# Another order of all steps, and other masked units, in a four-layer attention kernel on one core

## The chip, the core and the metric

The kernel runs on one core of a Trainium2 chip. The metric is the device time of one execution in microseconds (us), lower is better. TensorE is PE here, VectorE DVE, ScalarE ACT, GpSimd POOL, and SyncE, which issues the transfers, SP.

## The reference, cut to what matters

For each of 16 batch elements of 256 tokens x 256 features, a decoder block (masked self attention, cross attention, ReLU MLP) is followed by three cross attention blocks on the same context. All attention has 16 heads of 16 features. In the second block attention is limited to a window of 64 tokens to each side.

```
for b in 16 batches:
  x = ln(x + attn(x, x, mask_self))                  # "self"
  x = ln(x + attn(x, ctx, mask_cross)); x = ln(x + mlp(x))   # "cross"
  q = ln(x); x = q + attn(q, ln(ctx))                # "l1"
  a = attn(x, ctx, window 128); g = silu([a, x] @ Wg + bg)
  x = rms(a * g + x * (1 - g)); x = x - mean(x, tokens)      # "l2"
  x = x + attn(ln(x), ln(ctx)); x = x + gelu_mlp(ln(x))      # "l3"

attn: softmax(where(mask == 0, -large, q k^T) * scale) v, then @ Wo + bo
```

## The kernel before, in words

**Work.** The work of each batch and layer is cut into named steps: `q` and `keys` (projections), `qsplit`, `ksplit`, `qcopy`, `kcopy` (cut into high and low pieces, which SP copies into the stacks that the scores are computed from), `max0` to `max7`, `pieces`, `turn`, `exp0` to `exp7`, `weigh0` to `weigh3`, `out0`, `out1`, `mix0`, `mix1`, `outT`, `proj`, and norms (`ln`, `lnb`), transposes (`lnT`) and MLP steps (`hid0` to `hid3`, `hid_out`). There are 3,938 steps, 2,588 of which have work on PE.

**A unit.** The 16 heads of a layer are eight units of two heads. One unit fills two of the eight PSUM banks, one for each head. In step `max u` PE computes the scores of the unit (line 1399, four matmuls, two on each half of the array's rows) and DVE takes the negated row maxima. After four units POOL cuts the maxima into two pieces (lines 922 and 924), PE turns them (`turn`, line 1548), ACT copies the result (line 1009) and SP puts it under the queries with two transfers (line 759). In step `exp u` PE computes the transposed scores with the maximum taken off (line 1423), and ACT takes the exponential into one of four buffers (line 1002). `weigh g` multiplies the probabilities of two units with the values (line 1461; for l2 1464 to 1472), as 16 or 24 matmuls that stand side by side on quarters of the array's columns; `out` copies the sums (lines 1013, 1016), `mix` transposes them (line 1583) and DVE divides (lines 1263, 1265).

**Masks.** self, cross and l2 have one, in four ways, chosen for each unit by tables of bits (one word for each batch, one bit for each unit):

- on PE: `mask_unit` (line 1377) adds the mask into the two banks with four bfloat16 matmuls of 512 columns (384 for l2) ahead of the scores;
- primed (`PRIMED`): a step `pre` or `prx` before it, in which ACT copies the mask into the two banks (line 987); PE then adds the scores to it;
- added (`ADDED_L2`, max units only): PE writes bare scores, and DVE adds the mask and reduces in one instruction for each 256 (192) columns, four a unit, each with an accumulator read (line 1229), where otherwise two reductions do (line 1234). In self and cross each max unit that isn't primed is added;
- capped (`CAPPED`, exp units of l2 only): bare scores and exponentials, and DVE takes the minimum of the probabilities and a mask (line 1244), two instructions a unit.

**Order.** One list, `SCHEDULE`, sets the order of all steps. Each engine's program walks through it and issues what the step has for that engine, so each of the five queues is in the order of the list; an engine that waits in one step holds back its later ones. `ORDER` is a string of one character for each step, which names the lane that the next step is taken from. A batch has three lanes: `CHAIN` (with all max, exp, weigh and turn steps in a fixed order), `BESIDE` (loads and keys) and `PRIMES`; one more lane holds the setup. `place_banks` walks through the same list and gives each use of a bank the one that was left earliest. About three batches are under way at a time. Buffers: eight banks, four of probabilities (`PROB_BUFS`), two query stacks, three key stacks.

```
banks[i] = PSUM [128, 2, 256]; a unit fills two of the 8 banks
for step in SCHEDULE: pe: scores(step); act: exp(step); dve: maxima(step) ...
```

Of the kernel before, what the change touches and what calls it, by code (L numbers as in the profile page):

```python
# [1767 lines left out]
```

How the kernel before makes its waits and increments, by code:

```python
        def wait_free(eng, use):  # L587
            bank, n = HOMES[use]
            if n:
                before = USERS[bank][n - 1]
                if is_out(before):
                    eng.wait_ge(out_taken, OUT_NO.upto(before))
                elif is_split(before):
                    if before[2] == "q":
                        eng.wait_ge(query_low, QSPLIT_NO.upto(before[:2] + ("qsplit",)))
                    else:
                        eng.wait_ge(key_low, KSPLIT_NO.upto(before[:2] + ("ksplit",)))
                elif not is_unit(before):
                    eng.wait_ge(emptied[bank], emptyings(before))
                elif reader(before[0])[2][:3] == "max":
                    eng.wait_ge(maxed, T * MAX_NO.place[reader(before[0])] + before[1] + 1)
                else:
                    eng.wait_ge(exped, T * EXP_NO.place[reader(before[0])] + before[1] + 1)
            return banks[bank]
# [1 line left out]
        def unit_to_fill(pe, key, half):  # L607
            before = primer(key)
            if before is None:
                return wait_free(pe, (key, half)), filled_[HOMES[key, half][0]]
            pe.wait_ge(primed, T * PRIME_NO.place[before] + half + 1)
            bank = HOMES[before, half][0]
            return banks[bank], filled_[bank]
# [1 line left out]
        def wait_full_unit(eng, key, half):  # L616
            use = primer(key) or key, half
            bank = HOMES[use][0]
            eng.wait_ge(filled_[bank], fills(use))
            return banks[bank]
```

## Time and profile before

| | |
|---|---|
| median of 3 runs | 2433.91 us (2431.28 to 2435.63) |
| profiled execution | 2435.93 us, span 2434.1 us |
| mean granted clock of PE | 0.953 of full speed |
| busy PE, DVE, ACT, POOL | 2192.0, 1545.7, 1338.6, 434.0 us |
| instructions of DVE | 4541 |
| transfers | 160.75 MB, mean 66 GB/s |

The span runs from the first to the last instruction. Busy times of engines are the union of their instructions; in the groups of PE matmuls overlap, as the next starts before the last has drained, so a group's time is more than what it takes from PE.

### The profile page before, as it was taken

The numbers are of one execution on the slowest core, as the hardware profiler recorded it, in microseconds if no ns is written. First come the engines' busy times: TensorE is split into PE (matmuls) and PEld (weight loads), VectorE is DVE, ScalarE is ACT, GpSimd is POOL, SyncE is SP. The second block draws the span as 40 slices with busy tenths as digits, with TensorE's granted clock in tenths as the row PEclk, the third lists the DMA queues.
The fourth block names the chain that finished last, engine by engine and source line by source line (L and its number), as shares of the span: only waits on it lengthen the run. The fifth ranks groups of instructions, "written<-read, shape, count | busy, mean of one in ns | idle before, by whom it ended". The sixth has DMA issues, their size and how long they took to land.

```text
span 2434.1 us, 52047 instructions
## 1 busy us (share of the span) xinstructions
PE 2192.0 (90%) x18389; PEld 1577.8 (65%) x18389; DVE 1545.7 (64%) x4541; ACT 1338.6 (55%) x2752; POOL 434.0 (18%) x800
## 2 busy tenths in 40 slices
PE   6899999989998998999989899999999899998966
PEld 3566777656676675676767566766667576765644
DVE  5566677666657657566775767666756767576432
ACT  4454556666554656646464565555575654654522
POOL 3121012221102122111112222111222111121000
PEclk7799999989999999999999999999999999999987
DMA  7322132222211133212121322212222221211100
GB/s 225 99 66 72 46 80 67 78 73 59 72 50 56 36 103 86 58 47 64 49 59 53 106 78 71 54 46 57 75 65 84 73 59 41 57 56 51 43 15 12
DMA packets 163133, 160.75 MB, mean 66 GB/s; under 512 B 17984, under 2 KB 161600, under 8 KB 161856
## 3 DMA queue, kind: packets, MB, share of 16 engines
q1 hardware_dynamic: 162880, 157.41, 23.2%
q8 instruction: 154, 2.52, 0.4%
q14 instruction: 99, 0.81, 0.1%
HBM read 35.71 MB, written 4.19 MB: 16 GB/s over the span
## 4 chain that ended last, share of the span: by engine, by line
PE 51%; issue 21%; ACT 9%; DVE 6%; SPq 4%; POOL 4%; DMA 3%; POOLq 1%; DVEq 1%; ACTq 0%
PE bank L1366 15%; PE bank L1356 11%; ACT probs L1002 6%; PE bank L1461 5%; PE bank L1399 4%; PE bank L1423 4%; PE bank L1377 3%; SPq L745 3%; PE bank L1347 3%; DVE neg_max L1234 2%; PE bank L1583 2%; DVE bank L1229 2%; DMA query_stack<-max_rows 2%; POOL rstd L844 1%; POOL resid L854 1%
## 5 line engine op out<-in xcount | busy, mean ns | idle before, releaser
L1002 ACT ACTIVATE probs<-bank 128x512 f32<-128x512 f32 (+1 forms) x1280 | 645.7, 586 | 301.3 <-PE bank L1423 296.8
L1234 DVE TENSOR_REDUCE neg_max<-bank 128x2 f32<-128x512 f32 (+1 forms) x788 | 473.5, 658 | 163.1 <-PE bank L1399 160.4
L1366 PE MATMUL bank<-par,hidden_t 128*128 128x256 f32 x1792 | 433.8, 393 | 9.1 <-ACT hidden_t L936 6.0
L1366 PEld LDWEIGHTS bank<-par,hidden_t 128*128 128x128 f32 x1792 | 338.5, 194 | 71.3 <-ACT hidden_t L936 12.6
L1229 DVE CUSTOM_DVE_ANT_0 bank<-bank,neg 128x256 f32<-128x256 f32 x764 | 298.3, 459 | 91.0 <-PE bank L1399 90.1
L1356 PE MATMUL bank<-tok_t,par 128*128 128x256 f32 x1408 | 344.8, 395 | 4.2 <-ACT tok_t L936 2.9
L1461 PE MATMUL bank<-probs,values 128*17 128x256 f32 x4096 | 280.1, 399 | 21.7 <-ACT probs L1002 19.5
L1356 PEld LDWEIGHTS bank<-tok_t,par 128*128 128x128 f32 x1408 | 264.4, 195 | 50.9 <-ACT tok_t L936 6.0
L1399 PE MATMUL bank<-key_stack,query_stack 48*128 48x256 f32 x2048 | 235.3, 324 | 68.2 <-issue 20.2
L1423 PE MATMUL bank<-query_stack,key_stack 50*128 50x256 f32 x2048 | 270.7, 351 | 28.0 <-DMA query_stack<-max_rows 18.1
L1399 PEld LDWEIGHTS bank<-key_stack,query_stack 48*128 48x128 f32 x2048 | 159.9, 195 | 152.3 <-issue 94.7
L1423 PEld LDWEIGHTS bank<-query_stack,key_stack 50*128 50x128 f32 x2048 | 180.3, 195 | 118.5 <-issue 36.4
L922 POOL CAST max_pieces<-neg_max 128x16 fp32r<-128x16 f32 x160 | 36.0, 225 | 949.6 <-DVE neg_max L1234 592.3
L1461 PEld LDWEIGHTS bank<-probs,values 128*17 128x17 f32 x4096 | 100.3, 99 | 139.7 <-ACT probs L1002 47.8
L1044 ACT ACTIVATE hidden_t<-bank,par 128x256 f32<-128x256 f32 x256 | 107.0, 471 | 142.6 <-PE bank L1356 142.4
L1229 DVE DVE_READ_ACCUMULATOR2_ANT neg_max<- 128x1 f32 x984 | 138.6, 141 | 0.0
L1112 DVE TENSOR_TENSOR summed<-bank,resid 128x512 f32<-128x512 f32 x64 | 44.2, 690 | 121.1 <-PE bank L1366 120.8
L1009 ACT CAST max_rows<-bank 16x256 fp32r<-16x256 f32 x160 | 57.4, 358 | 108.4 <-PE bank L1548 106.3
L936 ACT COPY tok_t<-bank 128x512 f32<-128x512 f32 x96 | 56.9, 594 | 100.8 <-PE bank L1347 100.1
L1377 PE MATMUL bank<-neg_turned,ident_b 64*128 64x512 bf16 x462 | 94.0, 400 | 19.9 <-DMA query_stack<-max_rows 6.0
L1265 DVE TENSOR_TENSOR hidden_t<-bank,recip 128x256 f32<-128x256 f32 x160 | 100.6, 629 | 13.0 <-issue 1.3
L1583 PE MATMUL bank<-ident,hidden_t 128*128 128x128 f32 x640 | 96.5, 286 | 5.6 <-ACT hidden_t L1016 4.5
(165 smaller groups left out, 3037.0 us busy)
## 6 DMA issues: line engine op xcount, KB each, us to landing
query_stack<-query_pieces SPq DMA_DIRECT2D x480, 128.0 KB, 3.0
key_stack<-key_pieces SPq DMA_DIRECT2D x384, 128.0 KB, 3.1
query_stack<-max_rows SPq DMA_DIRECT2D x320, 8.0 KB
tok_t<-in_x_features SPq DMA_DIRECT2D x16, 256.0 KB, 2.8
m_in<-in_mask_self SPq DMA_DIRECT2D x16, 256.0 KB, 3.4
x_in<-in_x SPq DMA_DIRECT2D x16, 256.0 KB, 3.2
c_in<-in_ctx SPq DMA_DIRECT2D x16, 256.0 KB, 2.8
ctx_t<-in_ctx_features SPq DMA_DIRECT2D x16, 256.0 KB, 3.0
```

Source lines behind the costliest of these rows:

```text
L1002: a_.activation(probs[:, n % PROB_BUFS, i, :, 0:width(l)], bank[:, :, 0:width(l)], ACT.Exp, scale=SCALE[l]).then_inc(exped, 1)
L1044: last = a_.activation(hidden_buffer(b, l)[:, f, :], bank[:, k, :], func, bias=pv(bias)[:, f:f + 1])
L1229: last = v.tensor_tensor_reduce(bank[:, t, 0:k], bank[:, t, 0:k], mask_for_max(b, l)[:, t, 0:k], -1.0, LARGEST, ALU.add, ALU.min, neg_max[ ...
L1234: v.tensor_reduce(neg_max[:, n % HALVES, :, i, h], bank[:, :, 0:k], AX.X, ALU.max, negate=True).then_inc(maxed, 1)
L1265: v.tensor_tensor(out_tok(b, l)[:, t, :].rearrange("p (c d h) -> p h c d", c=C, h=HC), slots[:, :, 0:HD].rearrange("p (h c) d -> p h c d", ...
L1356: last = pe.matmul(bank[:, k, :], pv(weight, C)[:, c, column + k * P:column + (k + 1) * P], src[:, c, :], start=(k == 0 and c == 0), stop= ...
L1366: last = pe.matmul(bank[:, t, :], src[:, t * P:(t + 1) * P], weight, start=(t == 0 and n == 0), stop=(n == len(parts) - 1), skip_group_che ...
L1377: pe.matmul(unit[i][0][:, :, 0:n], identity[part(i, PART), :], mask[part(i, PART), :, 0:n], start=mask is masked, stop=False, skip_group_c ...
L1399: last = pe.matmul(bank[:, t, 0:n], queries[part(i, ROWS), u, t * P:(t + 1) * P], keys[part(i, ROWS), 0 if l == "l2" else u, columns(l, t) ...
L1423: last = pe.matmul(bank[:, k, 0:n], keys[part(i, MAX_ROWS), 0 if l == "l2" else u, k * P:(k + 1) * P], queries[part(i, MAX_ROWS), u, colum ...
L1461: last = pe.matmul(dst, values[b % SLOTS][:, k, head_in(NJ * g + j), :], p, start=(k == 0 and g % 2 == 0), stop=(k == T - 1), skip_group_c ...
L1583: last = pe.transpose(flatten(bank[:])[:, g * P:(g + 1) * P], out_t(b, l)[:, g, t * P:(t + 1) * P], ident)
```

## The change

The order string, its lanes and the tables of the masks are replaced. `ORDER` now has two characters for each step (kind of lane and batch), and a batch has seven lanes: `CHAIN` with only the max steps left in it of those of the units, in rising order, `BESIDE`, and one each for turning, exponentials, weighing, the copies ahead of max units and those ahead of exp units. `ADDED` is now a table for all three masked layers. The list has 3,924 steps, 14 fewer, all of them `pre` or `prx`. Nothing below `SCHEDULE` differs: the instructions of each step, buffers, waits and the placing of banks are the same code. The strings are cut here after their first lines:

```diff
--- before.py
+++ after.py
@@ -90,79 +90,66 @@
 MASKS = 2
 NEGS = 3
 
-ADDED_L2 = (
-        "11111111 00100000 00000000 11010010 00000000 01000001 00100011 11001011 "
-        "11000010 01111010 01000000 01110100 11111100 01110111 10001010 00001111")
+ADDED = {
+    "self": (
+        "10000001 11111111 11111111 11111111 11111110 11111111 11100111 11111111 "
+        "11111111 11111111 11111111 11111111 11111111 11111111 11111111 11111111"),
+    "cross": (
+        "00001111 11111111 11101011 11111111 11111111 11001111 11111111 10100111 "
+        "11011111 11111111 11111111 11111111 11111111 11111111 01100111 11110111"),
+    "l2": (
+        "11111111 00111111 00110110 11101111 00010110 10011111 01110101 11110111 "
+        "11111110 11111010 11010000 11110000 11111111 11111111 10111010 00000111"),
+}
 CAPPED = (
-    "00001010 00000000 00001111 00000110 10100000 10101000 00100000 11100000 "
-    "00101001 10101001 10000000 00000000 00101001 10101000 00101000 10101001"
-)
+    "00000011 00000000 01101111 00000110 11100100 11101110 11100000 11100000 "
+    "11111101 11101001 10101000 10000000 11111101 11101100 00000000 10110110")
 PRIMED = {
     ("self", "max"): (
-        "01010011 00011100 00000111 00000101 00000000 00000000 00000111 00010011 "
-        "00010010 00000001 00000000 00000000 00000000 00010111 00001010 00000000"),
+        "01111110 00000000 00000000 00000000 00000001 00000000 00011000 00000000 "
+        "00000000 00000000 00000000 00000000 00000000 00000000 00000000 00000000"),
+    ("self", "exp"): (
+        "00100000 00010000 00011110 00001000 00001000 00011110 00001100 00001000 "
+        "00000010 00000000 00000111 00000100 00001100 00001000 11101000 00000000"),
     ("cross", "max"): (
-        "10111000 01000010 00000000 01011110 11100001 10000000 10010100 10001000 "
-        "10001100 00000001 00001001 00000011 10111000 00000000 10001001 00001001"),
+        "11110000 00000000 00010100 00000000 00000000 00110000 00000000 01011000 "
+        "00100000 00000000 00000000 00000000 00000000 00000000 10011000 00001000"),
+    ("cross", "exp"): (
+        "10001000 10000000 00001000 11011000 11111100 00001000 11111110 10000000 "
+        "11001010 01001000 00011000 00101000 10001000 00000000 11111000 00001000"),
     ("l2", "max"): (
-        "00000000 00001100 00011110 00101101 11000000 10011110 01000000 00110100 "
-        "00001001 00000000 00000000 00000000 00000011 00001000 01010000 00000000"),
-    ("self", "exp"): (
-        "10000000 00000100 00000000 00000000 11001000 10010000 10000000 01000001 "
-        "00000000 00001000 00001111 00001000 00000101 00000000 10000000 00100000"),
-    ("cross", "exp"): (
-        "00000000 10000000 00000000 00000000 00000000 00000000 00000000 00000000 "
-        "00000000 00000000 00000000 10000000 00000000 00000000 11000000 10000000"),
+        "00000000 00000000 00000000 00010000 00000000 01100000 10000000 00001000 "
+        "00000000 00000000 00000000 00000000 00000000 00000000 01000000 11000000"),
     ("l2", "exp"): (
-        "00000000 00000000 00000000 10000000 00000000 01000000 00000000 00000000 "
-        "11010000 00000000 00000000 10000000 10000000 00000000 00000000 00000000"),
+        "11100000 00100000 00000000 01000000 00001000 00000000 00000000 00010000 "
+        "00000000 00000000 01000000 00000000 00000000 00000000 10000000 00001000"),
 }
 CHAIN = (
-    "self.loadxt self.ksplit self.kcopy0 self.kcopy1 self.q self.qsplit self.qcopy0 self.qcopy1 "
-    "self.maskt self.max0 self.max2 self.max1 self.max3 self.pieces0 self.max4 self.turn0 self.max6 "
-    "self.max5 self.max7 self.pieces1 self.exp0 self.exp3 self.exp1 self.turn1 self.exp2 self.weigh0 "
...
+    "self.loadxt self.ksplit self.kcopy0 self.kcopy1 self.q self.qsplit self.qcopy0 self.qcopy1 self.maskt "
+    "self.max0 self.max1 self.max2 self.max3 self.max4 self.max5 self.max6 self.max7 self.values self.mix1 "
+    "self.mix0 self.outT self.proj self.ln self.lnb self.lnT cross.q cross.qsplit cross.qcopy0 cross.qcopy1 "
...
 )
 BESIDE = (
     "self.loadc self.loadct self.loadx self.loadm self.inputs self.loadm2 self.ctxln l2.keys l2.ksplit "
-    "l2.kcopy0 l2.kcopy1 self.negc self.ctxlnb self.ctxnT cross.ksplit cross.kcopy0 cross.kcopy1 "
-    "l1.keys l1.ksplit l1.kcopy0 l1.kcopy1 l3.keys l3.ksplit l3.kcopy0 l3.kcopy1 "
-    ""
+    "l2.kcopy0 l2.kcopy1 self.negc self.ctxlnb self.ctxnT cross.ksplit cross.kcopy0 cross.kcopy1 l1.keys "
+    "l1.ksplit l1.kcopy0 l1.kcopy1 l3.keys l3.ksplit l3.kcopy0 l3.kcopy1 "
 )
-
-
-PRIMES = (
-    "self.pre1 self.pre3 self.pre4 self.pre6 self.pre5 self.pre7 self.prx0 self.prx3 self.prx1 self.prx2 "
-    "self.prx4 self.prx5 self.prx7 self.prx6 cross.pre0 cross.pre2 cross.pre1 cross.pre3 cross.pre4 cross.pre5 "
-    "cross.pre7 cross.pre6 cross.prx0 cross.prx1 l2.pre0 l2.pre1 l2.pre2 l2.pre3 l2.pre4 l2.pre5 l2.pre7 "
-    "l2.pre6 l2.prx0 l2.prx1 l2.prx3 "
-)
-
-
-def chain_steps():
-
-    return [tuple(step.split(".")) for step in CHAIN.split()]
-
-
-def beside_steps():
-    return [tuple(step.split(".")) for step in BESIDE.split()]
+TURNING = [f"{l}.{step}" for l in LAYERS for step in ("pieces0", "turn0", "pieces1", "turn1")]
+EXPONENTIALS = [f"{l}.exp{u}" for l in LAYERS for u in range(H // 2)]
+WEIGHING = [f"{l}.{step}" for l in LAYERS for step in ("weigh0", "weigh1", "out0", "weigh2", "weigh3", "out1")]
+PRIMES = [f"{l}.pre{u}" for l in HAS_MASK for u in range(H // 2)]
+EXP_PRIMES = [f"{l}.prx{u}" for l in HAS_MASK for u in range(H // 2)]
+LANES = {"c": CHAIN.split(), "b": BESIDE.split(), "t": TURNING, "e": EXPONENTIALS, "w": WEIGHING, "p": PRIMES,
+         "x": EXP_PRIMES}
 
 
 SETUP_STEPS = (
@@ -170,56 +157,86 @@
     "row_l1 turn_bo bg wg par8 "
 ).split()
 ORDER = (
-    "s0s0sAA000A00AA0AA0QQAAs0ABBAQ00QB1s0QR20000A0QB01011Q00B01AQ011Q01SRS0AQss10As0000B0B11A01Q0RsA01s1"
...
+    "c0c0ssb0b0b0c0c0c0ssssb0c0b0c0c0p0c0b1b0b1b0c1p0b0b0b0p0ssb0c0b1c0c0b0ssc0b1p0c1c0t0p0p0c1c0t0c1c0c1"
...
 )
-LANES = "0123456789abcdefABCDEFGHIJKLMNOPsQRSTUVWXYZghijkl"
-
-
-def prime_steps():
-    return [tuple(step.split(".")) for step in PRIMES.split()]
 
 
 def primes(b, l, step):
@@ -231,9 +248,7 @@
 def added(key):
 
     b, l, step = key
-    if step[:3] != "max" or primes(b, l, step):
-        return False
-    return l in ("self", "cross") or l == "l2" and ADDED_L2.split()[b][int(step[3:])] == "1"
+    return step[:3] == "max" and l in HAS_MASK and ADDED[l].split()[b][int(step[3:])] == "1"
 
 
 def capped(key):
@@ -252,11 +267,12 @@
 
 def schedule():
 
-    lanes = [(b, steps) for steps in (chain_steps(), beside_steps()) for b in range(B)]
-    lanes += [(B, [("setup", step) for step in SETUP_STEPS])]
-    lanes += [(b, prime_steps()) for b in range(B)]
-    left = {c: (b, iter(steps)) for c, (b, steps) in zip(LANES, lanes)}
-    return [key for key in [(left[c][0],) + next(left[c][1]) for c in ORDER] if runs(key)]
+    left = {"ss": iter([(B, "setup", step) for step in SETUP_STEPS])}
+    for kind, steps in LANES.items():
+        for b in range(B):
+            keys = [(b,) + tuple(step.split(".")) for step in steps]
+            left[kind + f"{b:x}"] = iter([key for key in keys if runs(key)])
+    return [next(left[ORDER[n:n + 2]]) for n in range(0, len(ORDER), 2)]
 
 
 SCHEDULE = schedule()
```

## Rows read from the trace of the kernel before

**Rows 1.** The page, part 1: busy us, share of span, instructions.

```profile
PE 2192.0 (90%) x18389; PEld 1577.8 (65%) x18389; DVE 1545.7 (64%) x4541; ACT 1338.6 (55%) x2752; POOL 434.0 (18%) x800
```

**Rows 2.** The page, part 4: the chain that ended last, by engine.

```profile
PE 51%; issue 21%; ACT 9%; DVE 6%; SPq 4%; POOL 4%; DMA 3%; POOLq 1%; DVEq 1%; ACTq 0%
```

**Rows 3.** Busy time in four stretches: length, engines (instructions), granted clock, DMA share, GB/s.

```profile
0.00:122.00 122.00, 90.17 (x644) 58.50 (x645) 68.60 (x230) 58.84 (x113) 33.97 (x53) 0.76 0.57 162
122.00:1217.00 1095.00, 1017.28 (x8653) 734.28 (x8652) 722.41 (x2080) 623.29 (x1296) 194.28 (x363) 0.97 0.23 65
1217.00:2312.00 1095.00, 1006.88 (x8580) 728.68 (x8579) 716.78 (x2132) 626.06 (x1281) 197.90 (x368) 0.98 0.22 63
2312.00:2434.00 122.00, 77.63 (x516) 56.30 (x515) 37.89 (x101) 30.44 (x63) 7.88 (x17) 0.76 0.05 14
```

**Rows 4.** Timeline of PE, 612 to 620 us: start, duration, line, tiles, count.

```profile
615.38 0.39 PE L1377 MATMUL bank<-neg_turned,ident_b 64*128 64x512 bf16 x2
...
616.15 1.99 PE L1366 MATMUL bank<-par,hidden_t 128*128 128x256 f32 x8
618.08 0.39 PE L1377 MATMUL bank<-neg_turned,ident_b 64*128 64x512 bf16 x2
...
618.77 0.39 PE L1377 MATMUL bank<-neg_turned,ident_b 64*128 64x512 bf16 x2
```

**Rows 5.** Timeline of PE: units without a mask, and l2 with and without.

```profile
411.95 0.50 PE L1399 MATMUL bank<-key_stack,query_stack 48*128 48x256 f32 x4
...
625.51 0.98 PE L1399 MATMUL bank<-key_stack,query_stack 48*128 48x256 f32 x12
...
1185.76 0.34 PE L1377 MATMUL bank<-neg_band,ident_b 64*128 64x384 bf16 x2
...
1186.31 0.34 PE L1377 MATMUL bank<-neg_band,ident_b 64*128 64x384 bf16 x2
...
273.62 0.69 PE L1399 MATMUL bank<-key_l,query_stack 48*128 48x192 f32 x8
...
1148.61 0.91 PE L1399 MATMUL bank<-key_l,query_stack 48*128 48x192 f32 x12
```

**Rows 6.** Groups by line and shape, PE: busy, mean ns, idle before them.

```profile
L1399 PE MATMUL bank<-key_stack,query_stack 48*128 48x256 f32 x2048 | 235.3, 324 | 68.2 <-issue 20.2 <-ACT bank L987 7.7 <-ACT probs L1002 7.7
```

**Rows 7.** Timeline of PE: transposes in a row, and ahead of a unit.

```profile
708.41 1.04 PE L1583 MATMUL bank<-ident,hidden_t 128*128 128x128 f32 x8
...
623.96 0.60 PE L1347 MATMUL bank<-ident,resid 128*128 128x128 f32 x4
624.49 0.50 PE L1399 MATMUL bank<-key_stack,query_stack 48*128 48x256 f32 x4
624.92 0.55 PE L1583 MATMUL bank<-ident,hidden_t 128*128 128x128 f32 x3
```

**Rows 8.** Timeline of DVE: units added, reduced and capped.

```profile
600.49 0.43 DVE L1229 CUSTOM_DVE_ANT_0 bank<-bank,neg 128x256 f32<-128x256 f32 x1 [0.25 <-PE bank L1399]
...
601.98 0.14 DVE L1229 DVE_READ_ACCUMULATOR2_ANT neg_max<- 128x1 f32 x1
...
633.36 4.88 DVE L1234 TENSOR_REDUCE neg_max<-bank 128x2 f32<-128x512 f32 x8 [1.71 <-PE bank L1399]
...
274.26 0.37 DVE L1229 CUSTOM_DVE_ANT_0 bank<-bank,neg_band 128x192 f32<-128x192 f32 x1 [2.67 <-PE bank L1399]
...
276.75 0.14 DVE L1229 DVE_READ_ACCUMULATOR2_ANT neg_max<- 128x1 f32 x1
...
1151.72 1.02 DVE L1234 TENSOR_REDUCE neg_max<-bank 128x2 f32<-128x384 f32 x2
...
2330.31 1.96 DVE L1244 SCALAR_TENSOR_TENSOR probs<-neg_band,probs 128x384 f32<-128x384 bf16 x4 [1.49 <-ACT probs L1002]
```

**Rows 9.** Groups by line and shape, ACT: copies of l2's mask into banks.

```profile
L987 ACT CAST bank<-neg_band 128x384 f32<-128x384 bf16 x70 | 31.5, 494 | 2.8 <-DVE summed L1112 1.7 <-DVE neg_max L1234 0.9
```

**Rows 10.** Who waited for whom, PE: us in total, times, longest wait.

```profile
PE bank L1461 <- ACT probs L1002: 19.5, 43, 2.0
```

More of the change, by code:

```diff
@@ L119 @@
 }
 CHAIN = (
[4 rows of a table removed]
-    "self.values self.mix1 self.mix0 self.outT self.proj self.ln self.lnb self.lnT cross.q cross.qsplit "
[16 rows of a table removed]
+    "self.loadxt self.ksplit self.kcopy0 self.kcopy1 self.q self.qsplit self.qcopy0 self.qcopy1 self.maskt "
+    "self.max0 self.max1 self.max2 self.max3 self.max4 self.max5 self.max6 self.max7 self.values self.mix1 "
+    "self.mix0 self.outT self.proj self.ln self.lnb self.lnT cross.q cross.qsplit cross.qcopy0 cross.qcopy1 "
[9 rows of a table added]
 )
@@ new lines @@
+    "c0t0x0c1c1c1e0e0e0b0c2b1sst0ssb0e0b0w0c1b1ssw0e0b1c1e0c1e0b0b0w0e0c1c1sst1w0w0w0c1t1c0c0c0c1c1ssc2c0"
+    "c1e1c0b1e1c2c0t1x1e1c0ssc2c0e1c0b2b2t1c0b1ssc2b1c0c0w1e1e1p0w1p0c0b1w1c0p0c0p0c0b1c0t0e1b1c2e1w1b2c0"
+    "b2t0c0w1x0c2w1c0c1b1c0t0b2e0ssc1c2c1b1e0e0e0ssc1sst0c2c2c2c2c1w0w0x0w0e0ssc2t2b1e0e0c1e0c2c1c2w0b1t2"
+    "w0b0w0c1c0c0b0c1ssc1c0c2c1e2c1e2c2c0c0c0x2b2c1c0b0e2e2w2t2b2b0t2c0c1c1c1c0c0x2c0c0c1e2c1b3w2c1c1t1w2"
+    "c0x2x2t1e2e2c0c1e2c0b2b2w2w2b2c0c0x1e1t1e1e1sssst1c0e1c0b2b2c0w2w1b2w1e1c0e1c2e1e1c2c0w1w1c0w1w1c0c2"
@@ new lines @@
+    "c1c1c0c0sst0c1b2c2c1c1t0b3c1c1c0c2c1b3e0c0c1c1c1c2c2c2c1b2c0c0t0b2c2c2c1b2c2c2c1t0c2e0e0e0c1b1c2w0e0"
+    "e0c1w0c1w0e0c2e0w0c2b1p2c1ssw0c2w0t2c2p2c1b1c0c0b1t2c2c1b2c0c2e2c1c1c2c0b2e2e2t2c1t2e2c1c1c1t1w2w2x2"
+    "w2e2e2c1c0t1e2e2c1c1w2w2w2c1t1b2e1e1c2c2c0t1c2c0c0c0e1e1w1c2e1c2w1w1e1e1e1b3c2c0w1w1c0b4w1c0c2c2c1c1"
+    "c0c0c0c2c1t0c2t0c1c2c1c2c0c0c0c1c1c2x0x0b2x0t0c1t0e0e0c1c2e0c2e0c2c1w0c2w0e0e0w0c1c1e0c2c1e0b4c1t1c2"
+    "w0w0c2c1w0c0c0c1b0c2c0c2c1b0c1t1t1c0c2c2x1c0b0t1c2c0e1e1e1b1e1c2t2c0w1w1w1e1c2e1c0t2e1c0e1c2b0c0c2w1"
@@ new lines @@
+    "w1w1c0c2t2e2e2c0t2c0c0w2b1e2e2c1c1e2e2w2e2e2c1w2c0w2c0c0c0w2c1w2c2c2c0c0c0c1b1t0t0c2c0c0c2t0c1e0c1c2"
+    "t0e0e0c2c2e0c2w0e0w0w0c1e0e0c1c1c2c2e0c2c2c2c2w0w0t2c2c2w0b1c1c0c0t2c1c2c2c1c0t2e2c1c1e2c0c0t2e2e2c0"
+    "w2c1e2e2w2c0e2e2c1c0w2w2w2c1c1b3c1w2c0c2c2c0t1c0c2c1c3c1c3c1t1c2c3b3c2b2t1c2b3c3c3t1e1c3c3b2e1c2c3c3"
+    "c0e1c3e1w1c3e1e1c2w1c0e1w1b4b2c2c3c2e1w1c3t3c3c3w1b2w1b3b3t3c2c1c1c3c2c2c2c2c1e3c3e3t3e3c1t3c1e3w3w3"
+    "c1x3b3b3w3e3c2e3b3e3e3c2c2c1w3w3c2c2w3b4c2c3t2c1c1b3c3b4b4t2c1c3c1c3c4c2e2c2c4c4e2c3c4t2c4c4b3c4c3c3"
@@ new lines @@
+    "c4c4b3t2c1e2e2b4w2c4e2c4w2e2c3c4w2b3c4b3e2b4b4e2c4b5t4c4c4t4c3w2p4b4c3w2c4w2e4b4c1c3e4c2c2e4e4b4t4b5"
+    "t4c2c3b4b4x4w4w4b4c2c2c2w4e4e4e4e4c3c3c3w4w4w4b4c4b4c3c2c4c4c2c3c3c3c4c2t3c3b5t3c4x3b5c4c2x3c2c4c3b5"
+    "b5b5e3b5c4e3e3c4t3c5c4c4x3c4b5c4c2t3c4e3c4x3w3w3b5w3e3c4b5e3e3c4e3c4c4w3w3b6c5t4w3c5t4c3c5b5c3c4c5x4"
+    "c5c5c5c3c4x4e4x4c3t4e4c5c3c3c3b3c3e4c5b3c5c3x4c3c5e4c5c3c3t5c5c5c5t4c3x4t5x4c3w4b3e4w4e4c3e4b5w4e4c3"
+    "w4e5c3e5c5w4x5w4c3e5e5c4c4t5t5b3c3x5c3b5x5c4c3w5c3w5e5e5w5c4c4c4x5c4e5e5c3c3w5w5w5c4c3c5c3c3t3b7c3c4"
```

101 lines of the change are left out of this document (58 added, 43 removed), and 26 rows, old and new, of the table CHAIN.

## The prediction

> **What bounds the kernel now.** I read the page's busy times first: TensorE (PE) is busy for 90% of the span, DVE for 64% and ACT for 55% [rows 1]. The chain of work that ended last says the same: over half of it is PE, a fifth "issue" on that path [rows 2]. Then the span in four stretches [rows 3]: in the two middle ones, 2,190 us together, PE is busy for 2,024 us at a granted clock of 0.97 to 0.98; the first and last 122 us have 90 and 78 us of PE work at 0.76, since few batches are alive there. So the end is set by how long PE takes for its list, and DVE, ACT and POOL matter only where PE waits for them. Matmuls overlap in the records, so what a step costs PE is read as the distance from its first start to the next step's first start, not as its busy time.
>
> **What the change is.** All 2,588 PE steps but the masks stay. Counted from the tables, the ways of a mask change as follows. On PE (four bfloat16 matmuls, line 1377): exp units of self and cross 231 to 188, l2 units (exp and max) 129 to 89. Added on DVE (line 1229): self and cross 191 to 231, l2 55 to 90. Capped on DVE (line 1244): 37 to 59. Copied by ACT (line 987): self and cross 90 to 93, l2 35 to 18. The order keeps the same plan: a step moves by 4 places of some 3,930 in the median, batch starts and the order in which batches end stay, and the last batch is alone for equally long. What it does change is how steps of one kind stand together: runs of score units on PE fall from 644 to 491 (single-unit runs from 288 to 98).
>
> **Masks off PE.** Masked exp units of self start 0.69 us apart (618.08 to 618.77) [rows 4]; four matmuls show 0.50 us and twelve 0.98, so an unmasked unit takes 0.24 and its mask 0.45. For l2 the same reading gives 0.55 with a mask and, from 0.69 for eight and 0.91 for twelve, 0.22 without, so 0.33 [rows 5]. 43 x 0.45 + 40 x 0.33 = 32.5 us. That is the upper end. The lower: an unmasked unit waits more easily, for a bank or its issue; units of line 1399 have 68.2 us of idle time before them, 0.13 us for each of 512 [rows 6]. If every unit that loses its mask gains that wait, 83 x 0.13 = 11 us come back and 21.5 stay. Both rows are equally near, so I take 27.
>
> **Fewer changes of kind.** Four transposes take 0.44 us when four more follow (1.04 less 0.60), but 0.53 us when a score unit follows (623.96 to 624.49), so 0.09 more [rows 7]. Leaving a run costs as much: a masked unit is followed by a dense step after 0.77 us (615.38 to 616.15) and by another masked unit after 0.69 [rows 4]. A run thus costs 0.18 us, and 153 fewer runs save 27 us. None of it is hidden: it is PE's own time. The bounds are 0, if these 0.09 us are waits that another order has elsewhere, and 0.19 a side where an unmasked unit is left (624.49, next step at 624.92, against 0.24), which would be 153 x 0.28 = 43 us. I take 27. The Trainium skill's page "TensorEngine Tiling (Array Packing)", section Key Properties, says that a change of the tiling mode drains TensorE; score units use half-height tiles and dense steps the whole array. By the rule each change would carry a fixed price and all 27 us would come; without it the sum would be nearer to 0 for this part. The rows above have such a price.
>
> **Longer runs cost something back.** An unmasked unit takes PE 0.24 us, and DVE takes 1.22 us to reduce it (eight halves in 4.88) or 1.63 to add and reduce it (600.49 to 602.12) [rows 8]. Four units fill the eight banks. Units that stand third or later in a run rise from 280 to 396. If each of the 116 waits once more as an average unit does (0.13 us), that is +15; the bounds are 0 and 116 x 0.98 = 114, where DVE's whole lag shows; I take 15, since other PE work stands behind most runs.
>
> **DVE's longer list.** An added unit costs DVE 0.41 us more than a reduced one (1.63 against 1.22), for l2 0.29 (274.26 to 276.89 is two units, 1.31 each, against 1.02); a capped unit costs 0.98 (four halves in 1.96) [rows 8]. 40 x 0.41 + 35 x 0.29 + 22 x 0.98 = 48 us more on an engine busy for 1,546 us of 2,434. It lies beside PE's work; if that cover is gone it costs up to those 48 us (rival below). POOL's pieces and the turn queue behind the last max of each half, and the mixes and norms queue behind a cap. ACT has 14 copies fewer: 17 l2 units at 2 x 0.45 us less three of the wider kind, four thirds of that, so 12 us less [rows 9], beside PE, at nothing.
>
> **Distances.** PE waits 19.5 us for the exponentials before the weighings of the four layers with whole rows [rows 10]. With PE's durations above, 99 of 320 weighings have under 1.5 us of PE work between their last exp unit and themselves in the old order, 56 in the new, and the missing time falls from 44 to 17 us. In proportion that is up to 12 of the 19.5 us; the low end is 0; I take 8, as l2's weighings have the same kind of wait. Turns are closer to their last max: 13 of 160 have under 2.5 us in the old order, 30 in the new, missing 9 and 14 us: +5. Distances of the other steps (turn to exp, mix, outT, proj, lnT) agree within a few us. Each queue is passed in the same way: on SP a turn's two transfers still stand among the stack copies, POOL's norms keep their places to a few steps, and the table loads of ACT fall from 34 to 32 with the changes between Gelu and the other functions, off the path.
>
> **Sum.** -27 - 27 + 15 - 8 + 5 = -42 us. The profiled execution took 2435.93 us with a span of 2434.1, 2.0 us above the median of the three runs, 2433.91. 2435.9 - 42 = 2394, and against the median 2392.
>
> **Rivals.**
> 1. Everything comes and the long runs cost nothing: -32 - 40 - 8 = -80, kept by the clock and by other waits to some -65: 2370. For: switches are PE's own time. Against: DVE needs four to six times PE's time for a unit. Chance 0.17 (below 2375).
> 2. Only part comes: the mask part at its low end, the switches at half, the runs at +15: -21 - 13 + 15 = -19: 2415. This also holds if the clock gives some back. In the four stretches PE ran 0.76 where it had least to do [rows 3], and a mask that PE no longer multiplies leaves it less to do. If the middle stretches fell from 0.975 to 0.965, that is 1% of 2,190 us, 22 us. The Trainium skill's page "TensorE: Matmul & The Clock Gate", section on what is actually happening, says that activity releases the throttle, so less activity speaks against this change. Chance 0.14 (2412 to 2429).
> 3. Slower: DVE becomes the bound within the attention stretches. Its place is the max units of lines 1229 and 1399, its price the 48 us of DVE's added work plus the 15 of longer runs, against -27 and -27 and nothing from the distances: +9: 2443. It decides once DVE, with its four units of banks, is behind PE in more than about nine tenths of the places where a unit was given to it. For: more units are added in a row and runs of three rise from 76 to 159. Against: DVE is busy for 64% and would be for 66%. Chance 0.10.
> 4. Nothing: the reordering only moves the same waits and the masks were under them: 2434. Chance 0.04.
>
> **How the numbers follow.** The forecast, 2375 to 2412, has 0.55. A measurement of this kernel can tell about 0.2%, 5 us, from no change. Faster by more than that: 0.55 + 0.17 + 0.14 = 0.86; within it 0.04; slower 0.10. For 8 in 10 the range takes the forecast, most of rival 2 and the upper half of rival 1: 2360 to 2430.
>
> **What would show it.** In the profile after: line 1377 with 376 + 376 matmuls for self and cross and 178 + 178 for l2; line 1229 with 1,284 accumulator reads; line 1244 x118; PE busy lower by 45 to 60 us, DVE higher by about 48. The waits of line 1461 for ACT below 19.5 us; those of line 1399 for DVE higher. I am wrong if PE's busy time falls by less than 30 us, if its idle time (242 us now) grows by over 25 us, or if the middle stretches' clock falls below 0.965.

## The result and the profile after

The changed kernel takes 2265.95 us (median of 4 runs, 2263.0 to 2276.06) beside 2432.6 for the kernel before on the same chip: ratio 0.9323, 95% interval 0.929 to 0.9356. The prediction was 2392 us with a range of 2360 to 2430. The direction was right. The size was wrong by 126 us, outside the range: the gain is 167 us, not 42. The profiled execution has a span of 2265.8 us.

The page after, part 1 (busy us, share, instructions) and the first lines of part 4 (the chain), which answer to [rows 1, 2]:

```profile
PE 2096.1 (93%) x18057; PEld 1545.7 (68%) x18057; DVE 1581.5 (70%) x5035; ACT 1318.5 (58%) x2722; POOL 433.0 (19%) x800
...
PE 53%; issue 23%; DVE 6%; ACT 6%; POOL 4%; SPq 3%; DMA 3%; POOLq 2%; DVEq 0%; ACTq 0%
```

PE is busy 96 us less (45 to 60 forecast), and what its span leaves idle fell from 242 to 170 us. DVE has 36 us more (48 forecast), ACT 20 less (12 forecast). The shape of the chain is as before. Busy time in four stretches, columns as in [rows 3]:

```profile
0.00:114.00 114.00, 88.45 (x627) 60.43 (x631) 70.21 (x236) 57.91 (x111) 33.90 (x53) 0.76 0.62 174
114.00:1133.00 1019.00, 968.53 (x8540) 721.99 (x8532) 746.79 (x2390) 624.82 (x1306) 196.61 (x370) 0.99 0.25 69
1133.00:2152.00 1019.00, 966.44 (x8439) 711.09 (x8439) 728.99 (x2321) 605.76 (x1245) 194.57 (x360) 0.98 0.24 67
2152.00:2266.00 114.00, 72.65 (x460) 52.20 (x458) 35.56 (x91) 29.97 (x61) 7.90 (x17) 0.76 0.07 20
```

The middle stretches shrank from 1095 to 1019 us each, and the granted clock in them did not fall: it rose from 0.97 to 0.99 in the first and stood at 0.98 in the second, as before. The ends gave 16 us together. Groups by line and shape after (lines stand 16 further down than before: 1393 was 1377, 1415 was 1399):

```profile
L1415 PE MATMUL bank<-key_stack,query_stack 48*128 48x256 f32 x2048 | 220.9, 315 | 55.7 <-issue 27.2 <-ACT bank L1003 8.1 <-DVE neg_max L1250 5.7
...
L1245 DVE DVE_READ_ACCUMULATOR2_ANT neg_max<- 128x1 f32 x1284 | 181.4, 141 | 0.0
...
L1393 PE MATMUL bank<-neg_turned,ident_b 64*128 64x512 bf16 x376 | 76.0, 397 | 4.6 <-DMA query_stack<-max_rows 2.4 <-DVE neg_max L1245 1.1 <-ACT probs L1018 0.3
L1393 PE MATMUL bank<-neg_turned_swapped,ident_swapped 64*128 64x512 bf16 x376 | 74.1, 387 | 0.0
```

The counts are the forecast ones (the numbers behind x). The idle time before the matmuls of units fell from 68.2 us [rows 6] to 55.7, though more units have no mask in front and more stand deep in a run: both were expected to raise it. Who waited for whom, PE (us in total, times, longest), after:

```profile
PE bank L1415 <- issue: 29.1, 27, 7.4
PE bank L1363 <- DVE norm L1107: 9.7, 7, 3.7
...
PE bank L1477 <- ACT probs L1018: 7.5, 20, 0.9
PE bank L1363 <- DVE hidden_t L1281: 6.6, 8, 1.4
...
PE bank L1564 <- POOL max_pieces L940: 4.7, 8, 1.5
...
PE bank L1382 <- ACT hidden_t L952: 4.2, 8, 0.7
...
PE bank L1599 <- ACT hidden_t L1032: 3.8, 8, 0.7
...
PE bank L1480 <- ACT probs L1018: 1.2, 6, 0.2
```

Two lines of the same view before:

```profile
PE bank L1464 <- ACT probs L1002: 10.6, 18, 1.7
PE bank L1548 <- POOL max_pieces L924: 10.3, 7, 2.9
```

The weighings' wait for the exponentials fell from 19.5 us [rows 10] to 7.5, and that of l2's (L1464, now L1480) from 10.6 to 1.2. The turns' wait for POOL's pieces (L1548, now L1564) fell from 10.3 to 4.7.

**A ledger of both spans.** Busy and idle times don't separate work from waits, as matmuls overlap. So each PE step was charged the distance from its first start to the next step's first start. For each kind of step and kind of follower the tenth percentile of that distance, over both traces, is its packed price. What a step took beyond its price is put down to a wait if the thing it needs (a bank, the exponentials, a turn's transfer) ended within 0.25 us before the next start, else to "other". Half of the time that PE's clock stood at 1.2 GHz and not 2.4 is shown by itself, taken as part of "other". It is the most that the slow clock can have cost, as PE did not work in all of that time: of 229 us at 1.2 GHz before PE was busy in 184, of 167 after in 136. The packed column is counts times prices, so it says how many steps of each kind follow one another, and not how a kernel ran. All in us, worked out from the traces; the 13 to 15 us that the three columns leave of the span are PE's start and its last step:

```
                                  span packed waits other  of it clock
before                            2434   1927   201   293   115
after                             2266   1860   137   254    84
old_order_copies_by_rule          2473   1927   221   311   128
old_order_new_masks               2507   1895   252   346   145
new_order_old_masks               2377   1892   198   274   108
new_order_copies_by_rule          2324   1860   167   283   105
old_order_runs_joined             2453   1912   223   304   128
new_order_runs_split              2321   1887   147   273    81
old_order_weighings_later         2428   1930   197   288   110
new_order_weighings_earlier       2335   1860   196   264    89
old_order_neighbours_swapped      2513   1927   229   344   125
new_order_neighbours_swapped      2388   1861   199   315   111
old_order_new_queue_places        2598   1927   242   416   197
new_order_old_queue_places        2503   1860   230   399   170
new_order_units_swapped           2309   1860   168   266    99
new_order_dense_swapped           2339   1861   172   292    86
new_order_dense_swapped_along     2370   1861   180   315   105
new_order_banks_dealt_otherwise   2291   1860   162   255    80
new_order_swapped_distances_kept  2304   1860   164   265    78
new_order_shortfalls_lowered      2336   1858   174   290   104
```

From before to after: packed -66 (-71 with each kernel's own tenth percentiles), waits -64, clock -31 (24 if only PE's busy time at 1.2 GHz counts), the rest of "other" -8. Of the waits, banks give 29 (85 to 56), exponentials ahead of a weighing 27 (45 to 18), a turn's transfers 8. The forecast had -54 for the first, +12 for the second, 0 for the third.

### The profile page after: what moved, and what is told of

Read it like the earlier page. It is cut to its first block, busy times and chain, and to the rows that moved or that the text cites. A ratio compares the mean times of both kernels' runs of the same rounds, so it can differ in the third digit from the quotient of the medians.

```text
span 2265.8 us, 51821 instructions
## 1 busy us (share of the span) xinstructions
PE 2096.1 (93%) x18057; PEld 1545.7 (68%) x18057; DVE 1581.5 (70%) x5035; ACT 1318.5 (58%) x2722; POOL 433.0 (19%) x800
## 4 chain that ended last, share of the span: by engine, by line
PE 53%; issue 23%; DVE 6%; ACT 6%; POOL 4%; SPq 3%; DMA 3%; POOLq 2%; DVEq 0%; ACTq 0%
PE bank L1382 15%; PE bank L1372 11%; PE bank L1477 5%; PE bank L1415 5%; PE bank L1439 5%; ACT probs L1018 4%; PE bank L1393 3%; PE bank L1363 2%; DVE neg_max L1250 2%; PE bank L1599 2%; SPq L761 2%; DMA query_stack<-max_rows 1%; DVE bank L1245 1%; POOL rstd L860 1%; POOL resid L870 1%
## 5 line engine op out<-in xcount | busy, mean ns | idle before, releaser
L1018 ACT ACTIVATE probs<-bank 128x512 f32<-128x512 f32 (+1 forms) x1280 | 637.9, 593 | 205.3 <-PE bank L1439 202.2
L1250 DVE TENSOR_REDUCE neg_max<-bank 128x2 f32<-128x512 f32 (+1 forms) x638 | 386.2, 667 | 72.6 <-PE bank L1415 71.0
L1382 PE MATMUL bank<-par,hidden_t 128*128 128x256 f32 x1792 | 426.5, 388 | 6.9 <-ACT hidden_t L952 4.2
L1245 DVE CUSTOM_DVE_ANT_0 bank<-bank,neg 128x256 f32<-128x256 f32 x924 | 359.6, 460 | 63.1 <-PE bank L1415 61.4
L1477 PE MATMUL bank<-probs,values 128*17 128x256 f32 x4096 | 273.2, 393 | 7.9 <-ACT probs L1018 7.5
L1439 PE MATMUL bank<-query_stack,key_stack 50*128 50x256 f32 x2048 | 257.2, 341 | 18.6 <-DMA query_stack<-max_rows 8.5
L1415 PE MATMUL bank<-key_stack,query_stack 48*128 48x256 f32 x2048 | 220.9, 315 | 55.7 <-issue 27.2
L1245 DVE DVE_READ_ACCUMULATOR2_ANT neg_max<- 128x1 f32 x1284 | 181.4, 141 | 0.0
L1245 DVE CUSTOM_DVE_ANT_0 bank<-bank,neg_band 128x192 f32<-128x192 f32 x360 | 116.1, 393 | 28.0 <-PE bank L1415 27.8
L858 POOL TENSOR_SCALAR var_eps<-mv 128x2 f32<-128x2 f32 x112 | 26.3, 235 | 444.6 <-DVE mv L1099 442.1
```

What stands on the lines that cost most here:

```text
L1018: a_.activation(probs[:, n % PROB_BUFS, i, :, 0:width(l)], bank[:, :, 0:width(l)], ACT.Exp, scale=SCALE[l]).then_inc(exped, 1)
L1245: last = v.tensor_tensor_reduce(bank[:, t, 0:k], bank[:, t, 0:k], mask_for_max(b, l)[:, t, 0:k], -1.0, LARGEST, ALU.add, ALU.min, neg_max[ ...
L1250: v.tensor_reduce(neg_max[:, n % HALVES, :, i, h], bank[:, :, 0:k], AX.X, ALU.max, negate=True).then_inc(maxed, 1)
L1382: last = pe.matmul(bank[:, t, :], src[:, t * P:(t + 1) * P], weight, start=(t == 0 and n == 0), stop=(n == len(parts) - 1), skip_group_che ...
L1415: last = pe.matmul(bank[:, t, 0:n], queries[part(i, ROWS), u, t * P:(t + 1) * P], keys[part(i, ROWS), 0 if l == "l2" else u, columns(l, t) ...
L1439: last = pe.matmul(bank[:, k, 0:n], keys[part(i, MAX_ROWS), 0 if l == "l2" else u, k * P:(k + 1) * P], queries[part(i, MAX_ROWS), u, colum ...
```

## The experiments

Two kernels differ in their order and in their choice of masks, so the first runs cross the two. The places of ACT's copies belong to both, and are set by one rule in all four: at most six places of the list ahead of the unit. Times are medians, ratios are to the kernel before on the same chip. The runs of this section lie on five chips, on which the kernel before took 2428.9 to 2434.4 us. So where two of them, or one of them and after, are compared across chips, a difference under some 5 us says nothing.

```
+AHEAD = (
+    "6666666666436666...
...
+def primed_ahead(steps):
...
-SCHEDULE = schedule()
+SCHEDULE = primed_ahead(schedule())
```

**Old order, new masks: 2512.99 us**, ratio 1.0344 (1.0308 to 1.0381). Tables `ADDED`, `CAPPED`, `PRIMED` of after in before.

> The order of before with the mask tables of after; each step that copies a mask stands up to six list places ahead of its unit. If the order brings the gain in waits and clock (theory O), only the masks' share comes: 27 to 33 us less than before, 2400 to 2410. If the choice of masks brings the waits down too (theory M), most of the gain comes: 2290 to 2340.

**New order, old masks: 2384.38 us**, ratio 0.9806 (0.9765 to 0.9847). The converse.

> The order of after with the mask tables of before; each copying step up to six places ahead of its unit. Theory O: 2295 to 2310, that is the time of after plus 30 to 45 us for the masks. Theory M: 2390 or more, as the masks are what makes PE wait less.

**New order, new masks, copies by the rule: 2321.97 us**, ratio 0.9545 (0.9506 to 0.9584).

> After, with its 111 copying steps put six places ahead of their units instead of at their own places. It tells what the rule of the two other kernels costs by itself. Theory O and M both expect 2266 to 2280; if it is over 2300, the places of the copies matter and the other two can't be read without this one.

**Old order, old masks, copies by the rule: 2479.52 us**, ratio 1.0202 (1.017 to 1.0234).

> Before, with its 125 copying steps put up to six places ahead of their units. It completes the two by two table of orders and masks. In the new order the rule cost 56 us. If a place-by-place fit of the copies to the order is what both orders have (theory F), it costs 40 to 70 here too: 2470 to 2500, and the new masks then cost the old order 10 to 40 us beside it. If only the new order is fitted to its copies, 2430 to 2445, and the new masks cost the old order about 75.

Theories O and M both failed. In the old order neither came near, and in the new one M missed by 6 us (2390 or more) and O by 74. The new masks cost 33 us in the old order (2513.0 less 2479.5) and bring 62 in the new (2384.4 to 2322.0). The order brings 95 us with the old masks and 191 with the new. The packed column falls by 32 us with the masks in either order; with each kernel's own tenth percentiles in place of the shared prices it is 36 in the old order and 30 in the new, so their own price was read well. It is the waits and the clock around them that turn the sign. In the old order the new masks raise waits from 221 to 252 us, in the new they lower them from 198 to 167. The rule alone costs 56 us in the new order (against 2266) and 49 in the old, as theory F had said. The parts do not add: each choice fits its order.

**Runs of score units.** Two versions change how many runs there are. In the old order 644 became 553 (91 steps moved); in the new, 491 became 644 (153 steps). In the cuts below a step of the old order is written out as batch, layer and step, since one character of its `ORDER` does not say which step it is; the new order is quoted as it stands.

```
-  5.l1.pieces1 3.l2.outT 5.l1.exp0 4.l2.rmsb
+  5.l1.pieces1 5.l1.exp0 3.l2.outT 4.l2.rmsb
...
-    e4c3e4c5c5w4w4w4c3b4
+    e4c3e4c5w4c5w4w4c3b4
```

Joined: **2456.4 us**, ratio 1.0107 (1.0086 to 1.0129). Split: **2331.99 us**, ratio 0.9585 (0.9549 to 0.962).

> Before, with 91 runs of score units fewer (644 to 553), by moving a unit or the step between two runs past one neighbour of another batch. Theory S (a run costs 0.18 us by itself): 2432 - 16 = 2416. Theory F (each step stands where its bank and its producer are just ready, so moves cost waits): the packed work falls by 16 but waits rise by more, 2435 to 2460.

> After, with 153 score units moved behind the next PE step of another batch, so that the runs of units are 644 again, as before. If a run costs PE 0.18 us by itself (theory S), this costs 153 x 0.18 = 27 us: 2290 to 2300. If long runs make PE wait for banks (the term of +15 us), it gives some of this back: 2275 to 2285. If runs do not matter, 2266 to 2270.

By the ledger the split adds 27 us packed, the 153 x 0.18 of the prediction, and the joining takes 15 (91 x 0.18 is 16); with each kernel's own tenth percentiles it is 33 and 21. Yet the joined kernel is 26 us slower than before on its chip (2430.7) and the split one 66 slower than after: 41 us and 39 beyond the price of the runs. The price of a run is right and is not the story. Nor do long runs show a cost here: the split leaves 111 fewer units third or later in a run, and waits are 10 us higher, not lower.

**Weighings.** 31 steps of the old order were moved so that weighings stand later behind their exponentials (99 close ones to 79), and 83 of the new so that they stand earlier (56 to 94).

```
-  6.self.negc 5.l2.weigh3 7.self.loadct 6.self.max1 5.l2.out1
+  6.self.negc 7.self.loadct 6.self.max1 5.l2.weigh3 5.l2.out1
...
-    e3e3e3e3c4c4w3w3c5c4w3b3
+    e3e3e3e3w3w3c4c4c5c4w3b3
```

Later: **2435.59 us**, ratio 1.0031 (1.0009 to 1.0053). Earlier: **2340.76 us**, ratio 0.9638 (0.9614 to 0.9662).

> Before, with weighings that have under 1.5 us of PE work behind their last exponential moved past up to four neighbours of other batches: 99 such become 79, the missing time falls from 44 to 35 us. If missing distance is paid for in full (theory D), 9 us less: 2423. If it is the fit as a whole (theory F), no gain or a loss: 2432 to 2450.

> After, with weighings moved ahead of neighbours so that 94 instead of 56 have under 1.5 us, missing 37 instead of 17 us. Theory D: 20 us more, 2286. If the distances hardly matter, 2266 to 2272. Theory F: over 2295, as what is moved also shifts the banks of its neighbours.

Putting them back early in the new order gives the waits of before, by the waits of PE:

```profile
PE bank L1477 <- ACT probs L1018: 25.0, 51, 1.3
```

The ledger has 45.5 us for exponentials ahead of weighings (18 in after, 45 before): these 27 us of waits are the distances'. The other 48 us of the 75 that this version loses do not stand ahead of weighings: its bank waits rise by 22. Moving weighings in the old order took 8 us off their wait and brought nothing in the whole.

**Exchanges that change no count.** Now 200 pairs of neighbouring PE steps of different batches and the same kind were exchanged in each order. Runs, changes of kind, close weighings (56 to 57) and packed work stay.

```
-    b7w7w7w7e7c5e7c5e7c5e7b7c5t5w7
+    b7w7w7w7c5e7e7e7c5e7c5b7c5t5w7
...
-  7.self.exp5 5.l3.max3 7.self.exp7 5.l3.max1
+  7.self.exp5 7.self.exp7 5.l3.max3 5.l3.max1
```

New order: **2393.67 us**, ratio 0.9846 (0.9812 to 0.988). Old: **2520.59 us**, ratio 1.0368 (1.0328 to 1.0407).

> The new order with 200 pairs of TensorE steps changed about (of 2,588): each pair are neighbours, of different batches and of the same kind (score units beside score units, 128-row work beside 128-row work, a turn beside a turn). The runs of score units (491), the changes of kind (1,307), the weighings closer than 1.5 us behind their last exponential (57 for 56) and the turns short of 2.5 us (30) stay; masks stay. Theory F (the new order is matched place by place to when banks are emptied, so that what its places are worth is in no count): slower by 15 us or more, 2280 to 2330 us, packed work of TensorE unchanged at 1860 us within 5, waits for banks up by over 10 us from 56. Rival C (the order's worth lies in what can be counted: runs, distances): within 6 us of 2266 us, since every count is kept.

> The same 200 exchanges of like neighbours in the order of before, counts kept (644 runs, 99 and 97 close weighings). If both orders are matched place by place to their banks (F), it is slower by as much as the new order is by its swaps, 15 us or more. If only the new order is matched (F1), it moves by less than 6 us. If only counts matter (C), it moves by less than 6 us, and so does the new order.

The new order loses 128 us and the old one 92 (against 2428.9 on that chip), where theory F had named 14 to 64 us for the new one. The packed column stays within 1 us, as it must when the counts stay. So both orders are worth more than orders that are alike in all of these counts: they are matched place by place, in the words of theory F, and what the match is worth stands in none of the counts on which my forecast rested.

**Queue places.** PE's own order was kept, and the 1,104 steps that run on other engines alone were placed, by up to 3 us, where the other order has them.

```
-    c5t5w7w7c7c5w7c6t5b9c7c7c5
+    c5t5w7w7c5c6t5c7w7b9c7c7c5
...
-  6.self.max5 6.self.pre7 6.self.max7 6.self.prx0 5.l2.rms 7.self.loadm2
+  6.self.max5 5.l2.rms 6.self.pre7 6.self.max7 6.self.prx0 7.self.loadm2
```

New order, old places: **2509.0 us**, ratio 1.0338 (1.0289 to 1.0387). Old order, new places: **2594.42 us**, ratio 1.0674 (1.0638 to 1.0711).

> The new order of TensorE's steps as it is, but the 1,104 steps that run on no TensorE (norms, splits and copies of queries and keys, pieces, outputs) are placed between their neighbours as the order of before places them: as great a share of the way from the last TensorE step that they follow to the first that follows them, by at most 3 us from where they are; 778 move, 400 earlier, 378 later, by 1.26 us in the mean over all. Theory Q (a good part of the gain is where these steps stand in VectorE's, ScalarE's and GpSimd's queues): 2300 us or more, packed work unchanged, waits on VectorE and ScalarE higher. Rival P (the order of TensorE's own steps carries it): 2266 to 2285 us.

> The converse: the order of before for TensorE's steps, its 1,104 other steps placed as the new order places them (737 move, 282 earlier, 455 later, by at most 3 us, 1.31 us in the mean over all). Theory Q: faster by 10 us or more than 2434 us. Rival P: 2425 to 2445 us. If places fit only together with their own order of TensorE's steps (F): slower by 10 us or more, as its counterpart in the new order.

Neither set of places is the better one, and mixing costs 243 and 166 us, the first more than the whole change brings. Each set came over only as distances in time, so what the runs show is that an order pays for moves of its queue steps by 3 us or less. That each set fits its own order agrees with this, but other moves as large, of no order's own, were not tried. The middle stretches of the first of them, whose matmuls are those of after:

```profile
126.00:1251.00 1125.00, 1003.31 (x8493) 742.21 (x8494) 748.43 (x2377) 621.93 (x1298) 195.11 (x368) 0.95 0.22 62
1251.00:2376.00 1125.00, 991.24 (x8396) 721.49 (x8395) 730.88 (x2320) 602.54 (x1236) 193.78 (x362) 0.95 0.21 60
```

The clock is 0.95 where after has 0.99 and 0.98. Waits and the rest of "other" without the clock grew by 152 us (307 to 459), and the clock column by 86 (71 if only PE's busy time at 1.2 GHz counts).

**Which exchanges cost.** The 200 exchanges of the new order were split by kind: 113 of units, 87 of 128-row steps. Then the 87 were repeated with 66 moves of the queue steps that follow them.

```
-    e4c3w4c5c3e4e4t3w4c3e4t3e4c3c3
+    e4c3w4c5e4c3e4t3w4e4c3t3e4c3c3
...
-    c8x6e6c8c7c8c5x6t6e6x6
+    c8x6e6c8c5c8c7x6t6e6x6
...
-    c5x6c7t6b7x6c5x6e6c8c8
+    c5x6c7t6x6c5b7x6e6c8c8
```

Units: **2310.02 us**, ratio 0.949 (0.9468 to 0.9512). 128-row steps: **2340.48 us**, ratio 0.9611 (0.9595 to 0.9626). Moved along: **2366.66 us**, ratio 0.9713 (0.9692 to 0.9735).

> Of the 200 exchanges that cost the new order 128 us, the 113 of score units alone. What takes a unit out of its bank is part of the same step and moves with it, so no queue step is left at a place that was right for another order. Theory H (a queue step stands close behind the TensorE step that it waits for, and all behind it in its engine's queue wait with it): 2266 to 2300 us. Theory K (the order is matched to when banks come free): over 2325 us, as more than half of the exchanges are here.

> The other 87 exchanges alone, of 128-row steps (mix, hid, lnT, outT, q, proj, keys and the like); the steps that take their results out by way of lists (norms, splits, outputs) stay where they are. H: 2330 to 2400 us, most of the 128 us. K: 2300 us or less, since these hold a bank each and not two.

> The same 87 exchanges, and 66 moves of the queue steps that follow an exchanged step in its batch: each keeps its distance in TensorE time behind it, as in the new order. H: over half of what the 87 exchanges alone cost comes back, so 2266 to 2320 us. If the cost lies in TensorE's own order (a step that now comes sooner than its input is ready, or later than its reader wants it): within 15 us of the run before it.

44 and 75 us: together 119 of the 128, so the halves nearly add. Theory H fell: with the queue steps moved along it is 26 us slower still, not faster. Theory K had over 59 us for the units and at most 34 for the others, and missed both. The 128-row exchanges brought steps too close to their inputs, which the waits of PE in the run with these 87 alone show line by line (compare those of after above):

```profile
PE bank L1363 <- DVE norm L1107: 19.1, 10, 4.9
PE bank L1363 <- DVE hidden_t L1281: 16.5, 19, 1.7
PE bank L1382 <- ACT hidden_t L952: 11.2, 19, 1.0
PE bank L1599 <- ACT hidden_t L1032: 11.0, 18, 1.1
```

These four lines rose from 24.3 to 57.8 us. The exchanges of units raised the ledger's waits for banks that DVE empties from 36 to 63 us and left those that ACT empties (19.5 to 22).

**Banks.** The order and each queue were kept, and every tenth use of a bank took the one left second earliest (2,796 of 3,708 uses then stand in another bank).

```
-        bank = min(fit, key=lambda k: (left_at[k], bits[k], k))
+        fit.sort(key=lambda k: (left_at[k], bits[k], k))
+        bank = fit[1 if len(homes) > 200 and len(homes) % 10 == 0 and len(fit) > 1 else 0]
```

**2293.88 us**, ratio 0.9426 (0.9398 to 0.9453).

> The new order and every engine's queue as they are. Of each ten uses of a bank of PSUM one takes the bank that was left second earliest in place of the one left earliest (2,796 of 3,708 uses stand in another bank than before, since each choice shifts the later ones). K: over 40 us slower than 2266 us, waits for banks up by over 20 us from 56. H: within 15 us of 2266 us.

28 us slower, between both theories' numbers. The ledger's bank waits rise by as much, 56 to 84, with no more time at 1.2 GHz: in this run a us of waiting for a bank goes with a us of time.

**Distances that can be counted.** If the match is distances that I had not counted, exchanges chosen by them should cost nothing or bring something. The shortfalls were summed for every step that needs another's result and for every bank between its last reader and its next taker. One run takes 154 exchanges that keep the sums, one takes 156 that lower them.

```
-    p7b6w5c7c5p7t7c6c5b6t7c7
+    p7b6w5c7c6p7t7c5c5b6t7c7
...
-    c5b5t6e6c7e6e6c7x6c5w6c5x6w6b5
+    c5b5t6e6e6c7e6c7x6w6c5c5x6w6b5
```

Kept: **2316.6 us**, ratio 0.9514 (0.9484 to 0.9543). Lowered: **2336.91 us**, ratio 0.9605 (0.9586 to 0.9624).

> The new order with 154 exchanges of like neighbours (108 of units, 46 of 128-row steps), each taken only where the summed shortfalls stay: for every TensorE step that needs another's result, what its distance behind it in TensorE time lacks to the latency; for every bank, what the time from its last reader's step to its next taker lacks to 1.75 us. The first sum goes from 130 to 120 us, the second from 222 to 216. At what the 113 and the 87 exchanges cost (0.39 and 0.85 us each), 154 blind ones would cost 81 us. Theory S (the shortfalls are what the order is worth): 2250 to 2285 us. Theory F (place by place): 2310 to 2360 us.

> The new order with 156 exchanges of neighbours of different batches and any kind, each taken only where it lowers the sum of: 0.18 us for each run of score units, the shortfalls of TensorE steps behind their inputs (half of it for turns and first exponentials) and half of the banks' shortfalls below 1.75 us. Runs go from 491 to 472, the weighings' shortfall from 16.9 to 12.7, the 128-row steps' from 76.7 to 61, the banks' from 222 to 183 us; the sum falls by 45 us. Theory S: 2215 to 2255 us, faster than the new order. Theory F: 2290 us or more, as every set of exchanges before it, whatever it counted.

Theory S fell. The version that every count calls better than after is 71 us slower, and the one that should be alike is 51 slower. Blind exchanges would have cost 81 by the two rates above, so the sums are worth something, but most of the loss stands outside them. By the waits of PE in the lowered one:

```profile
PE bank L1363 <- DVE hidden_t L1281: 21.4, 18, 3.4
PE bank L1363 <- DVE norm L1107: 15.9, 9, 3.7
```

Line 1281 takes a mix out of its bank on DVE, and its longest wait is 3.4 us where after has 1.4. A count with one latency for each kind of step cannot see this. Aligned with the list, a reduced unit of after is out of its banks 2.45 us (median) after its first matmul started, but one in ten takes over 3.9 us; DVE can be at another step's work, which is not shown for each of them. That it is this spread which the orders are matched to is a guess that fits the runs, but no run isolates it: it stays open.

## Why the prediction was wrong

The gain was 127 us larger by the ledger than the sum, and its terms share that so: bank waits 44 (+15 forecast, -29 measured), distances 32 (-3, -35), clock 31 at most (0, -31), packed work 12 (-54, -66), the rest 8.

**Masks off PE** (27 forecast, bounds 21.5 to 32.5): the packed ledger gives 32 in either order, the upper end. The give-back for units without a mask, 11 us, depends on the order: under the new one waits fell by 31 us with the new masks, under the old one they rose by 31. No row of a mean idle time could tell that.

**Fewer changes of kind** (27): right within its bounds. The order alone takes 35 us off the packed column, and 153 runs put back cost 27 of it. The tenth percentiles, read from the traces of before and after, stand behind both numbers; with each kernel's own they are 40 to 46 and 33. Each change has a price in both traces: four transposes take 0.44 us ahead of other 128-row work and 0.53 ahead of a unit. The Trainium skill's page "TensorEngine Tiling (Array Packing)", section Key Properties, says that a change of tiling mode drains TensorE. The traces agree, with 0.09 us for a change and 0.18 for each run.

**Longer runs** (+15): the step that failed first. It priced a wait from a count, units deep in a run times the mean idle time before a unit. The waits for banks fell by 29 us instead, although the deep units are there as counted. Nor did splitting the runs again bring any wait back. Why the new order waits less for banks, beyond that its places fit better, stays open.

**Distances** (-8 and +5): the second failed step. Its base was one row, 19.5 us of line 1461 [rows 10]. L2's line and the waits that the profile put down to others were left out; by the ledger it was 45 us before and 18 after, and the run with earlier weighings gave all 27 back. The +5 for closer turns did not come: the turns' wait for POOL's pieces fell from 10.3 to 4.7 us, though 30 and not 13 stand close, and their transfers kept PE 8 us less. The sentence that the distances of the other steps "agree within a few us" was not contradicted, and it misled: sums of distances do not tell these orders apart.

**DVE and ACT at nothing**: right as to PE. DVE's work grew by 36 us, and PE's waits of over 0.15 us that DVE ended fell from 68 to 47 us in total.

**The clock**: forecast unchanged, with a loss as the rival. It gave back 24 to 31 us. In rivals 1 and 2 I let less work on PE lower the clock. By the rows it went with the waits: 0.99 and 0.98 in the middle of after, 0.95 with the same matmuls and more waits. I had gone by the total of work, when the work per time rose, from 90 to 93%. The Trainium skill's page "TensorE: Matmul & The Clock Gate", section "What's actually happening", says that activity releases the throttle. The runs agree: less work in all, but a larger busy share, and less time at 1.2 GHz.

**The rivals**: rival 3, DVE as the bound, did not occur. Rival 1 had the right sign and half the size. That an order as a whole could be matched better to its masks, banks and queues, place by place, was no rival at all. No row shows it, but the idle 242 us and the up to 115 lost to the clock bounded it from above, and the range should have reached for a part of them.

## What to carry to other kernels

Where an order of thousands of steps is written out whole, counts of it (runs, distances, shortfalls) price its packed work to some 10 us and its waits hardly at all: 200 exchanges that keep runs, changes of kind and close weighings cost 92 and 128 us. So bound a new order by all of the idle and slow-clock time of the old profile, not by what can be counted. And do not judge masks, banks or queue places under an order that was made for others, as the same masks cost 33 us under one order and brought 62 under the other.

## What the runs showed of the hardware

Time at 1.2 GHz rises with PE's waits: 167 us in after, and 338 with the same matmuls, rule for the banks and masks under other queue places. For 152 us more of waits and gaps the slow clock took 71 to 86 on top, about half. The link is loose: the exchanges of units and those of 128-row steps have 335 and 378 us of waits and gaps (waits and "other" less the clock column), and 99 and 86 in the clock column.

The work between waits was steady. The nine kernels with the new masks and order and 491 runs have one packed price by their counts. Worked out anew for each from its own trace (the tenth percentiles of that trace alone, steps grouped a little finer) it is 1894 to 1905 us, while their spans go from 2266 to 2503.
